# Eight routed experts summed by TensorE with an identity instead of by VectorE

## The chip, the cores and the metric

The kernel runs on the 8 cores of one Trainium2 chip as one program. Each core takes one of 2 sequences and computes it as far as its own block of 128 tokens needs; it writes 128 of the 1024 output rows. The time is the device time of the slowest core in microseconds (us); lower is better. PE is TensorE, DVE VectorE, ACT ScalarE, POOL GpSimd and SP SyncE. SBUF is the on-chip working memory, PSUM the memory into which TensorE writes and adds.

## What is computed

A decoder layer: a state-space mixer, a cross attention, and a block with routed attention and a mixture of experts, each followed by a layer norm over 128 channels. The change touches only the end of the last block:

```
hs  = x + attn_out
n2  = layernorm(hs, ln2_w, ln2_b)
rw2 = gating(n2, moe_sim, moe_gates)             # tokens x 8 experts
inter   = gelu(einsum('btc,eci->btei', n2, w1))
moe_out = einsum('btei,eic,bte->btc', inter, w2, rw2)
ffn = hs + moe_out
x   = layernorm(x + ffn)                         # the output
```

For one core that is `x3 = layernorm(hx + sum over e of rw2[:, e] * down_e)`, where `hx = x + hs` and `down_e = gelu(n2 @ w1[e]) @ w2[e]`, each 128 tokens x 128 channels in 32-bit floats.

## The kernel before

The program is written out by hand, one instruction list for each engine, with semaphores between them; nothing is scheduled by a tool. An instruction's place in its engine's list is its place in the code. PSUM is one tensor `ps` of 8 banks of 512 floats a partition; the trace calls every bank `ps`. `prod` is a buffer of the mixer that is used again under the name `xe` (four pieces of 512 columns); `late` is one that holds `inter`, `att_own` and `rw_own`; `const` holds the identity `ident`; the trace shows `x3` as `x`.

The work at the end of a core's program, in order:

- Line 1312 (DVE) multiplies the attention output with the routing weights, 4 experts in one instruction of 128x512, twice. Line 894 (PE) then sums 8 products of 128x128 with `w_o` in one PSUM bank (`O_BANK`): the first 4 wait for the first of the two multiplies, the last 4 for the second. Line 1318 (DVE) reads the sum into `hs`.
- A layer norm gives `n2`; line 1322 makes `hx`, line 900 transposes `n2`, line 905 multiplies it with `w1`, lines 911 and 912 with the router, and line 1584 (ACT) applies the gelu.
- Lines 1186 to 1229 (DVE, with POOL for a root and an exponential) compute the routing weights `rw_moe`.
- Line 917 (PE) multiplies `inter` with `w2`: 8 experts, each 128x128, 4 to a PSUM bank (`DOWN_BANKS`). `down_psum` counts the two banks.
- Lines 1336 and 1338 (DVE) weigh and add the experts one by one into two running sums, `x3p` (which begins with `hx`) and `x3q`; each step waits for the sum of two steps before by `acc_done`. Line 1341 adds the two.
- The last layer norm: line 1080 takes statistics, 1083 gathers them, 1092 adds the epsilon, POOL's line 1652 takes the root, line 1098 applies it, and line 389 (SP) sends `x3` out.

PE writes a 32-bit product of 128x128 as two instructions in the trace, each with its own load of the stationary operand (shown as PEld). `fill` puts products on PE whose results nobody reads.

Of the kernel before, what the change touches and what calls it, by code (L numbers as in the profile page):

```python
# [19 lines left out]
ALU = mybir.AluOpType  # L20
# [3 lines left out]
P = 128  # L24
# [24 lines left out]
E = 8  # L49
# [56 lines left out]
def decoder_layer(nc, a, out):  # L106
    with ExitStack() as ctx:
        def sb(name, shape, dt=F32):
            return ctx.enter_context(nc.sbuf_tensor(name, shape, dt))
# [4 lines left out]
        ps = ctx.enter_context(nc.psum_tensor("ps", [P, 8, 512], F32))  # L114

        def bank(i, rows=P):
            return ps[0:rows, i, :]
# [8 lines left out]
        def cst(name, rows=P):  # L126
            return const[0:rows, AT[name][0]:AT[name][1]]

        ident = cst("ident")
# [84 lines left out]
        mv = sb("mv", [P, KH, 2])  # L214
        mv2 = sb("mv2", [P, HALVES, KH, 2])
        var_eps = sb("var_eps", [P, 2 * KH])
        rstd = sb("rstd", [P, 2 * KH])
# [27 lines left out]
        hx = sb("hx", [P, C])  # L245
# [3 lines left out]
        rw_moe = sb("rw_moe", [P, 1, E])  # L249
        x3p = sb("x3p", [P, C])  # L250
        x3q = sb("x3q", [P, C])
        euler = sb("euler", [P, E])
        x3 = sb("x3", [P, C])
# [20 lines left out]
        xe = prod[:].rearrange("p i (n h) t -> p (i n) h t", h=HV)  # L274
# [47 lines left out]
        def spread_bank(g):  # L322
# [5 lines left out]
        A_SC, ATT, O_BANK = 5, 0, 1  # L328
        UP_BANKS, DOWN_BANKS = (2, 5), (3, 4)
# [15 lines left out]
            "x2own_ready", "rwbown_psum", "rwown_ready", "xeown_ready", "aq_psum", "aq_ready", "as_psum", "amax_ready",  # L345
            "aexp_done", "arw_ready", "apT_psum", "apT_ready", "att_psum", "attown_ready", "o_psum", "hs_ready", "acc_done",
            "n2_ready", "n2T_psum", "n2T_ready", "n2sq_ready", "hx_ready", "h_psum", "inter_ready", "down_psum",
            "x3_ready", "stored", "expa_ready")}

        block = ctx.enter_context(nc.Block())  # L350

# [41 lines left out]
        def _(pe):  # L393
# [521 lines left out]
            for e in range(E):  # L915
# [3 lines left out]
                if e % EP == EP - 1:  # L919
                    mm.then_inc(s["down_psum"], 1)  # L920

        @block.vector
        def _(dve):
            chain = [0]

            def link(ins):

                chain[0] += 1
                ins.then_inc(s["dve_chain"], 1)
                dve.wait_ge(s["dve_chain"], chain[0])  # L930
# [145 lines left out]
            def norm_stats(blocks, mv_, twice=False):  # L1076

                n = len(blocks)
                for k, block_ in enumerate(blocks):
                    last = dve.bn_stats(stats[:, k, :], block_)  # L1080
                link(last)
                for k in range(n):
                    last = dve.bn_aggr(mv_[:, k, :], stats[:, k, :])
                link(last)

                if roots[0]:
                    dve.wait_ge(s["rstd_ready"], roots[0])
                if roots[0] > HALVES:
                    dve.wait_ge(s["resid_ready"], min(roots[0] - HALVES, HALVES))
                if twice:  # L1090
                    dve.tensor_scalar(var_eps[:, n:2 * n], mv_[:, :, 1], 1.0 + LN_EPS, LN_EPS ** 2, ALU.mult, ALU.add)
                dve.tensor_scalar(var_eps[:, 0:n], mv_[:, 0:n, 1], LN_EPS, None, ALU.add).then_inc(s["var_ready"], 1)  # L1092
                roots[0] += 1

            def norm_apply(dst, src, mv_, r, ready):
                dve.wait_ge(s["rstd_ready"], roots[0])
                for k, (d_, s_) in enumerate(zip(dst, src)):
                    last = dve.tensor_scalar(d_, s_, mv_[:, k, 0:1], r[:, k:k + 1], ALU.subtract, ALU.mult)
                last.then_inc(s[ready], 1)
# [163 lines left out]
            EP = E // 2  # L1263
# [26 lines left out]
            for k in range(K):  # L1290
                block_ = nT[:, P * k:P * (k + 1)]
                if k:
                    dve.wait_ge(s["nTown_ready"], k)
                    ins = dve.scalar_tensor_tensor(nT_own[:], block_, is_own[:, k:k + 1], nT_own[:], ALU.mult, ALU.add)
                else:
                    ins = dve.tensor_scalar(nT_own[:], block_, is_own[:, k:k + 1], None, ALU.mult)
# [30 lines left out]
            gate_weights(2, 1, idle, ranked, rw_moe[:])  # L1327
            dve.wait_ge(s["hx_ready"], 1)

            for e in range(E):  # L1330
                dve.wait_ge(s["down_psum"], e // EP + 1)
                got, total = ps[:, DOWN_BANKS[e // EP], P * (e % EP):P * (e % EP) + P], (x3p, x3q)[e % 2][:]
                if e >= 2:
                    dve.wait_ge(s["acc_done"], e - 1)
                if e == 1:
                    ins = dve.tensor_scalar(total, got, rw_moe[:, 0, e:e + 1], None, ALU.mult)
                else:
                    ins = dve.scalar_tensor_tensor(total, got, rw_moe[:, 0, e:e + 1], total if e else hx[:], ALU.mult, ALU.add)
                ins.then_inc(s["acc_done"], 1)
            dve.wait_ge(s["acc_done"], E)  # L1340
            dve.tensor_tensor(x3p[:], x3p[:], x3q[:], ALU.add).then_inc(s["acc_done"], 1)
            dve.wait_ge(s["acc_done"], E + 1)
            norm_stats([x3p[:]], mv)
            norm_apply([x3[:]], [x3p[:]], mv, rstd, "x3_ready")

        @block.scalar
        def _(act):
# [428 lines left out]
```

## Time and profile before

| what | us |
|---|---|
| median of 3 runs (lowest to highest) | 173.17 (173.07 to 173.5) |
| the profiled execution | 172.72 |
| its span, the slowest core (of 8 cores: 167.6 to 170.9) | 170.9 |
| busy in the span: PE, DVE, ACT, POOL | 132.4, 120.2, 74.5, 68.2 |
| DVE lines 1336 and 1338, start of the first to start of the statistics of line 1080 | 2.52 |

The span is from the first to the last instruction of the slowest core; the profiled execution's own time is 1.8 us longer than its span. Times in the rows below are from the start of the span.

### The profile page before, as it was taken

How to read it: one execution, taken by the hardware profiler on the slowest of the kernel's cores; microseconds unless marked ns; L12 is line 12 of the kernel's file. 1: busy time of each engine (PE TensorE's matmuls, PEld its weight loads, DVE VectorE, ACT ScalarE, POOL GpSimd, SP SyncE). 2: the span in 40 equal slices, each digit the busy share in tenths (PEclk: the TensorE clock that was granted, in tenths of full speed). 3: DMA queues.
4: the chain of work that ended last, by engine and by line, in shares of the span. 5: the costliest groups of instructions: out<-in, count | busy, mean ns of one | idle time of the engine just before them, and what ended most of it. 6: DMA issues, size and time to landing. Idle time of an engine off the chain costs nothing.

```text
span 170.9 us, 2348 instructions; the slowest of 8 cores (167.6 to 170.9 us)
## 1 busy us (share of the span) xinstructions
PE 132.4 (77%) x807; PEld 85.7 (50%) x807; DVE 120.2 (70%) x218; ACT 74.5 (44%) x166; POOL 68.2 (40%) x67
## 2 busy tenths in 40 slices
PE   7569994579959559679677779778799699999960
PEld 6357682325323222255223267447468478876650
DVE  0258699957999989999999992993693755025373
ACT  0005889787953784553702046464502112170310
POOL 1035104996939456654767410062035700000321
PEclk9957998589978987999999999999999969999997
DMA  3899980000000000000000000000000000000000
GB/s 94 224 245 224 256 224 1 0 0 2 2 0 0 0 0 0 0 0 4 2 0 0 0 0 4 0 2 4 0 2 4 0 0 0 4 0 0 0 0 17
DMA packets 9518, 5.62 MB, mean 33 GB/s; under 512 B 840, under 2 KB 9173, under 8 KB 9506
## 3 DMA queue, kind: packets, MB, share of 16 engines
q1 hardware_dynamic: 9506, 5.47, 12.5%
q8 instruction: 6, 0.10, 0.2%
q14 instruction: 6, 0.05, 0.1%
HBM read 5.40 MB, written 0.07 MB: 32 GB/s over the span
## 4 chain that ended last, share of the span: by engine, by line
DVE 36%; PE 31%; issue 11%; ACT 9%; POOL 6%; DMA 4%; SPq 1%; DVEq 1%; POOLq 0%; ACTq 0%
DVE states L1059 13%; DVE ps L1033 7%; DMA x<-in_x 4%; PE ps L788 4%; PE ps L798 4%; PE ps L429 3%; ACT decay L1418 3%; PE ps L439 2%; PE ps L681 2%; PE ps L779 2%; POOL prod L1641 2%; POOL soft L1641 1%; DVE xs_max L1144 1%; PE ps L894 1%; PE ps L524 1%
## 5 line engine op out<-in xcount | busy, mean ns | idle before, releaser
L524 PE MATMUL ps<-prod,const 128*128 128x512 f32 x60 | 32.8, 674 | 2.9 <-POOL prod L1641 2.8
L1641 POOL TENSOR_TENSOR prod<-states,c_rep 128x1024 f32<-128x1024 f32 x10 | 23.7, 2370 | 18.1 <-DVE states L1059 16.4
L1059 DVE TENSOR_TENSOR_SCAN states<-decay,ps 128x1024 f32<-128x1024 f32 x11 | 25.1, 2286 | 4.0 <-ACT carry L1430 2.8
L1652 POOL TENSOR_TENSOR rstd<-var_eps,minus_half 128x2 f32<-128x2 f32 (+1 forms) x6 | 3.9, 654 | 52.8 <-DVE var_eps L1092 52.8
L1033 DVE TENSOR_TENSOR ps<-du,ps 128x1024 f32<-128x1024 f32 x16 | 19.6, 1228 | 1.0
L1418 ACT ACTIVATE decay<-delta,neg_a 128x255 f32<-128x255 f32 x44 | 18.6, 496 | 0.6 <-DVE delta L993 0.6
L524 PEld LDWEIGHTS ps<-prod,const 128*128 128x128 f32 x60 | 11.6, 210 | 14.6 <-issue 9.8
L498 PE MATMUL ps<-bc_parts,sel 96*128 96x256 bf16 x32 | 6.5, 287 | 12.0 <-DVE ps L1033 12.0
L1641 POOL TENSOR_TENSOR prod<-states,late 128x1024 f32<-128x1024 f32 x5 | 11.8, 2350 | 8.6 <-DVE states L1059 8.5
L498 PEld LDWEIGHTS ps<-bc_parts,sel 96*128 96x128 bf16 x32 | 2.6, 98 | 22.5 <-issue 22.0
L1059 DVE TENSOR_TENSOR_SCAN states<-late,ps 128x1024 f32<-128x1024 f32 x5 | 11.4, 2286 | 0.7 <-DVE ps L1041 0.6
L1437 ACT ACTIVATE c_rep<-ps 128x512 f32<-128x512 f32 x11 | 6.5, 592 | 9.1 <-PE ps L509 9.1
L429 PE MATMUL ps<-xsT,conv_k 128*128 128x256 f32 x32 | 9.9, 472 | 0.0
L798 PEld LDWEIGHTS ps<-w_v,prod 128*128 128x128 f32 x64 | 9.0, 209 | 0.6 <-issue 0.2
L788 PE MATMUL ps<-prod,w_k 128*128 128x256 f32 x32 | 9.3, 414 | 0.0
L798 PE MATMUL ps<-w_v,prod 128*128 128x128 f32 x64 | 9.2, 294 | 0.0
L1418 ACT ACTIVATE late<-delta,neg_a 128x255 f32<-128x255 f32 x20 | 8.5, 497 | 0.0
L429 PEld LDWEIGHTS ps<-xsT,conv_k 128*128 128x128 f32 x32 | 7.7, 249 | 1.4
L1271 DVE TENSOR_TENSOR prod<-nT,ps 128x512 f32<-128x512 f32 x8 | 5.4, 682 | 4.2 <-PE ps L779 4.2
L404 PE MATMUL ps<-pick_bf,ident_bf 128*128 128x512 bf16 x30 | 8.3, 379 | 0.0
L1484 ACT ACTIVATE xp<-xp 128x1232 f32<-128x1232 f32 x4 | 4.9, 1228 | 6.8 <-DVE xp L1155 6.8
L509 PE MATMUL ps<-bc_parts,sel 96*128 96x256 bf16 x32 | 6.7, 294 | 1.1 <-ACT late L1437 1.1
(246 smaller groups left out, 261.7 us busy)
## 6 DMA issues: line engine op xcount, KB each, us to landing
w<-in_L_ffn_w SPq DMA_DIRECT2D x2, 512.0 KB, 7.4
conv_k<-in_L_attn_conv_k SPq DMA_DIRECT2D x1, 512.0 KB, 4.9
w_k<-in_L_ffn_k_proj SPq DMA_DIRECT2D x1, 512.0 KB, 6.9
w_v<-in_L_ffn_v_proj SPq DMA_DIRECT2D x1, 512.0 KB, 8.8
w_q<-in_L_ffn_q_proj SPq DMA_DIRECT2D x1, 512.0 KB, 9.1
w_o<-in_L_ffn_o_proj SPq DMA_DIRECT2D x1, 512.0 KB, 7.7
const<-in_consts SPq DMA_DIRECT2D x1, 258.0 KB, 5.7
x<-in_x SPq DMA_DIRECT2D x2, 128.0 KB, 4.4
```

What stands on the lines that cost most here:

```text
L404: pe.matmul(bank(at), ident_bf[:], pick_bf[:].rearrange("p k t -> p (k t)"), start=True, stop=True)
L429: mm = pe.matmul(ps[:, conv_bank(hf, g), conv_col(hf, g):conv_col(hf, g) + TH], conv_k[:, t, P * g:P * g + P], xsT[:, g, TH * hf + t:TH * ...
L498: mm = pe.matmul(ps[:, u % 2, TH * i:TH * (i + 1)], sel32[:, 2 * m + i, :], bc_parts[:, hf, :], start=True, stop=True)
L509: mm = pe.matmul(ps[:, C_BANK, TH * i:TH * (i + 1)], sel32[:, NS + 2 * m + i, :], bc_parts[:, hf, :], start=True, stop=True)
L524: mm = pe.matmul(bank(y_bank(hf)), ident, products_of[u][:, HV * i:HV * (i + 1), :], start=(m == 0 and i == 0), stop=(m == PAIRS - 1 and i ...
L788: mk = pe.matmul(ps[:, K_BANKS[hf], 0:TH], w_k[:, e, :], xe[:, g % 4, i, :], start=(e == 0), stop=(e == E - 1), skip_group_check=True)
L798: mv_ = pe.matmul(ps[:, V_BANKS[hf], P * k:P * (k + 1)], xe[:, g % 4, i, P * k:P * k + P], w_v[:, e, :], start=(e == 0 and k == 0), stop=( ...
L1033: dve.tensor_tensor(d_bu.rearrange("p (n h) t -> p n h t", n=2), du[:, hf].unsqueeze(1).to_broadcast([P, 2, HV, TH]), halves_of(u % 2).uns ...
L1059: dve.tensor_tensor_scan(states[:, u % 2].rearrange("p q t -> p (q t)"), decay[u % 3].rearrange("p q t -> p (q t)"), d_bu.rearrange("p q t ...
L1418: act.activation(decay[u % 3][:, q, 1:], delta[:, hf, h, 1:], ACT.Exp, scale=neg_a[:, h, n:n + 1]).then_inc(s["decay_ready"], 1)
L1437: act.activation(c_rep[u % 3].rearrange("p n t -> p (n t)"), bank(C_BANK), ACT.Copy).then_inc(s["crep_ready"], 1)
L1641: pool.tensor_tensor(products_of[u].rearrange("p (n h) t -> p n h t", n=2), states[:, u % 2].rearrange("p (n h) t -> p n h t", n=2), c_rep ...
```

## The change

VectorE multiplies the four experts of one PSUM bank with their weights in one instruction of 128x512, twice, and writes them to `xe`. TensorE adds: first `hx`, then the eight weighted blocks, each as a product with the identity, all in `O_BANK`. The last layer norm's statistics and its application read that bank.

```
+            pe.wait_ge(s["hx_ready"], 1)
+            pe.matmul(ps[:, O_BANK, 0:P], ident, hx[:], start=True, stop=False)
+            for j in range(2):
+                pe.wait_ge(s["acc_done"], j + 1)
+                for e in range(EP):
+                    mm = pe.matmul(ps[:, O_BANK, 0:P], ident, xe[:, j, e // 2, P * (e % 2):P * (e % 2) + P], start=False,
+                                   stop=(j == 1 and e == EP - 1))
+            mm.then_inc(s["x3_psum"], 1)
...
-            for e in range(E):
-                dve.wait_ge(s["down_psum"], e // EP + 1)
-                got, total = ps[:, DOWN_BANKS[e // EP], P * (e % EP):P * (e % EP) + P], (x3p, x3q)[e % 2][:]
-                if e >= 2:
-                    dve.wait_ge(s["acc_done"], e - 1)
-                if e == 1:
-                    ins = dve.tensor_scalar(total, got, rw_moe[:, 0, e:e + 1], None, ALU.mult)
-                else:
-                    ins = dve.scalar_tensor_tensor(total, got, rw_moe[:, 0, e:e + 1], total if e else hx[:], ALU.mult, ALU.add)
-                ins.then_inc(s["acc_done"], 1)
-            dve.wait_ge(s["acc_done"], E)
-            dve.tensor_tensor(x3p[:], x3p[:], x3q[:], ALU.add).then_inc(s["acc_done"], 1)
-            dve.wait_ge(s["acc_done"], E + 1)
-            norm_stats([x3p[:]], mv)
-            norm_apply([x3[:]], [x3p[:]], mv, rstd, "x3_ready")
+            for j in range(2):
+                dve.wait_ge(s["down_psum"], j + 1)
+                dve.tensor_tensor(xe[:, j].rearrange("p i (e c) -> p (i e) c", c=P),
+                                  bank(DOWN_BANKS[j]).rearrange("p (e c) -> p e c", e=EP),
+                                  rw_moe[:, 0, EP * j:EP * (j + 1)].unsqueeze(2).to_broadcast([P, EP, P]),
+                                  ALU.mult).then_inc(s["acc_done"], 1)
+            dve.wait_ge(s["x3_psum"], 1)
+            total = ps[:, O_BANK, 0:P]
+            norm_stats([total], mv)
+            norm_apply([x3[:]], [total], mv, rstd, "x3_ready")
```

On TensorE the rows at the end of its program, as a difference (an `x8` is eight products; each row's bracket is what it waits for):

```order
 L404 MATMUL ps<-pick_bf,ident_bf 128x512 x3
 L917 MATMUL ps<-w_2,late 128x128 [waits inter_ready] x8
+L923 MATMUL ps<-hx,const 128x128 [waits hx_ready]
+L927 MATMUL ps<-prod,const 128x128 [waits acc_done]
+L927 MATMUL ps<-prod,const 128x128 x3
+L927 MATMUL ps<-prod,const 128x128 [waits acc_done]
+L927 MATMUL ps<-prod,const 128x128 x3
 L107 UNCONDITIONAL_BRANCH
```

Nine products stand behind line 917, where the program ended before; the second and the sixth of them wait for VectorE.

On VectorE the end of the program before, from the seventh and eighth of the eight weighing steps to the output's last step (the first six stand ahead of these, in the same two forms but for the first two, which begin the sums):

```order
L1338 SCALAR_TENSOR_TENSOR x3p<-ps,rw_moe,x3p 128x128 [waits acc_done,down_psum]
L1338 SCALAR_TENSOR_TENSOR x3q<-ps,rw_moe,x3q 128x128 [waits acc_done,down_psum]
L1341 TENSOR_TENSOR x3p<-x3p,x3q 128x128 [waits acc_done]
L1080 BN_STATS stats<-x3p 128x6 [waits acc_done]
L1083 BN_AGGR mv<-stats 128x2 [waits dve_chain]
L1092 TENSOR_SCALAR var_eps<-mv 128x1 [waits resid_ready,rstd_ready,dve_chain]
L1098 TENSOR_SCALAR x3<-x3p,mv,rstd 128x128 [waits rstd_ready]
```

And the same place in the program now, up to the output's last step:

```order
L1238 TENSOR_TENSOR rw_moe<-g_w,g_rs 128x8 [waits dve_chain]
L1341 TENSOR_TENSOR prod<-ps,rw_moe 128x512 [waits down_psum,hx_ready,dve_chain]
L1341 TENSOR_TENSOR prod<-ps,rw_moe 128x512 [waits down_psum]
L1089 BN_STATS stats<-ps 128x6 [waits x3_psum]
L1092 BN_AGGR mv<-stats 128x2 [waits dve_chain]
L1101 TENSOR_SCALAR var_eps<-mv 128x1 [waits resid_ready,rstd_ready,dve_chain]
L1107 TENSOR_SCALAR x3<-ps,mv,rstd 128x128 [waits rstd_ready]
```

Two multiplies stand where nine instructions stood, and the statistics wait for TensorE, where they waited for VectorE's own last addition.

## Rows read from the trace of the kernel before

**Rows 1.** The chain that ended last, its end: start us, us, what.

```profile
163.67 4.29 issue
```

**Rows 2.** Timeline, 162.4 to 169.3: start us, us, engine, line, operation, output<-inputs.

```profile
163.11 1.95 PE L917 MATMUL ps<-w,late 128*128 128x128 f32 x16
...
164.69 0.35 DVE L1338 SCALAR_TENSOR_TENSOR x3p<-ps,rw_moe,hx 128x128 f32<-128x128 f32 x1
...
166.51 0.34 DVE L1338 SCALAR_TENSOR_TENSOR x3q<-ps,rw_moe,x3q 128x128 f32<-128x128 f32 x1
...
167.21 0.29 DVE L1080 BATCH_NORM_STATS2 stats<-x3p 128x6 f32<-128x128 f32 x1
...
168.57 0.35 DVE L1098 TENSOR_SCALAR x<-x3p,mv,rstd 128x128 f32<-128x128 f32 x1 [0.66 <-POOL rstd L1652]
```

**Rows 3.** Timeline, 153.7 to 157.2: the attention's weighing and sum.

```profile
153.73 1.28 DVE L1312 TENSOR_TENSOR late<-late,ps 128x512 f32<-128x512 f32 x2 [2.46 <-PE ps L888]
...
154.47 2.05 PE L894 MATMUL ps<-w_o,late 128*128 128x128 f32 x16 [0.35 <-DVE late L1312]
...
156.66 0.35 DVE L1318 SCALAR_TENSOR_TENSOR hs<-ps,a_rec,x_own 128x128 f32<-128x128 f32 x1 [1.65 <-PE ps L894]
```

**Rows 4.** By line, single instructions: ns min/median/max, first and last start us.

```profile
L1312 DVE TENSOR_TENSOR late<-late,ps x2: 679/684/690, 153.7 to 154.3; 128x512 f32<-128x512 f32 x2
...
L894 PE MATMUL ps<-w_o,late x16: 275/275/377, 154.5 to 156.3; 128*128 128x128 f32 x16
L917 PE MATMUL ps<-w,late x16: 272/275/275, 163.1 to 164.8; 128*128 128x128 f32 x16
```

**Rows 5.** Timeline, near 62.5: the mixer's sums by the identity, behind POOL's `prod`.

```profile
62.46 0.30 PEld L524 LDWEIGHTS ps<-prod,const 128*128 128x128 f32 x2 [0.69 <-POOL prod L1641]
62.46 3.16 PE L524 MATMUL ps<-prod,const 128*128 128x512 f32 x4 [0.41 <-POOL prod L1641]
```

**Rows 6.** Timeline, 158 to 161: `hx`, and VectorE released by a single wait on TensorE.

```profile
158.77 0.28 DVE L1322 TENSOR_TENSOR hx<-hs,x_own 128x128 f32<-128x128 f32 x1
...
160.38 0.36 PE L912 MATMUL ps<-ones,n2sq 128*128 128x1 f32 x2
...
160.78 0.16 DVE L1186 TENSOR_SCALAR g_ss<-ps 128x1 f32<-128x1 f32 x1 [1.72 <-PE ps L912]
```

**Rows 7.** By line, a wide multiply with weights spread along the columns.

```profile
L1155 DVE TENSOR_TENSOR xp<-ps,xs_max x4: 1430/1438/1441, 96.5 to 114.3; 128x1232 f32<-128x1232 f32 x4
```

**Rows 8.** By line, layer norm steps that read PSUM (`ps`) and SBUF (`x3p`).

```profile
L1080 DVE BATCH_NORM_STATS2 stats<-ps x4: 272/280/298, 80.4 to 100.8; 128x6 f32<-128x128 f32 x4
...
L1080 DVE BATCH_NORM_STATS2 stats<-x3p x1: 295/295/295, 167.2 to 167.2; 128x6 f32<-128x128 f32 x1
...
L1098 DVE TENSOR_SCALAR x<-ps,mv,rstd x4: 385/401/402, 89.1 to 103.1; 128x128 f32<-128x128 f32 x4
...
L1098 DVE TENSOR_SCALAR x<-x3p,mv,rstd x1: 346/346/346, 168.6 to 168.6; 128x128 f32<-128x128 f32 x1
```

**Rows 9.** By line, four transposes with the identity: one instruction each.

```profile
L882 PE MATMUL ps<-const,late x4: 272/273/280, 151.2 to 151.5; 128*128 128x128 f32 x4
```

**Rows 10.** Stretches of core 3: us, busy us (instructions) of five engines, granted clock, DMA.

```profile
137.90:140.00 2.10, 2.10 (x9) 1.80 (x9) 1.65 (x5) 0.00 (x0) 0.00 (x0) 0.58 0.00 0
...
163.10:165.10 2.00, 1.95 (x17) 1.75 (x15) 1.30 (x9) 0.00 (x0) 0.57 (x1) 1.00 0.00 0
165.10:167.00 1.90, 0.00 (x0) 0.00 (x0) 1.87 (x8) 0.00 (x0) 0.00 (x0) 1.00 0.00 0
```

**Rows 11.** The same of core 5, around and behind its last product (161.7).

```profile
161.80:164.70 2.90, 0.00 (x0) 0.00 (x0) 2.65 (x11) 0.00 (x0) 0.04 (x1) 1.00 0.01 3
164.70:167.20 2.50, 0.00 (x0) 0.00 (x0) 0.35 (x1) 0.00 (x0) 0.51 (x1) 0.52 0.09 26
```

**Rows 12.** Timelines: four products (8 instructions) of line 798, at two places.

```profile
133.55 1.05 PE L798 MATMUL ps<-w_v,prod 128*128 128x128 f32 x8
...
139.28 1.91 PE L798 MATMUL ps<-w_v,prod 128*128 128x128 f32 x8
```

More of the change, by code:

```diff
@@ L347, in decoder_layer @@
             "n2_ready", "n2T_psum", "n2T_ready", "n2sq_ready", "hx_ready", "h_psum", "inter_ready", "down_psum",
-            "x3_ready", "stored", "expa_ready")}
+            "x3_psum", "x3_ready", "stored", "expa_ready")}
         block = ctx.enter_context(nc.Block())
```

## The prediction

> **What bounds the kernel now.** All eight cores run the same list, and the time is that of the slowest, core 3, with a span of 170.9 us. First the chain that ended last, at its end: from 163.67 it has one piece of 4.29 us called "issue" [rows 1], that is, time in which it could not name a releaser. So the timeline of that stretch has to say what ran. It shows VectorE busy almost without a gap: the first weighing step starts at 164.69, the eighth at 166.51, and the layer norm's statistics at 167.21 [rows 2]. Between 165.10 and 167.00 VectorE is busy for 1.87 of 1.90 us, and TensorE, ACT and POOL for nothing [rows 10]. TensorE's last product ran from 163.11 to 165.06 in the group of line 917 [rows 2], and its first bank was full before 164.69, or VectorE would have waited there. So VectorE alone sets the end in this stretch. The start to start time that the change replaces is 167.21 - 164.69 = 2.52 us; what stands behind it (statistics, POOL's root, application, the output's DMA) stays and moves with it.
>
> **What goes and what comes.** Nine VectorE instructions go. Their pace is (166.51 - 164.69) / 7 = 0.26 us a step [rows 2]. Two multiplies of 128x512 come on VectorE, nine products of 128x128 on TensorE, and one handover each way. The kernel has a twin of the new sequence some 11 us earlier: line 1312 weighs four experts at a time, twice, from PSUM, and line 894 sums eight 32-bit products in the same bank behind it, four after each multiply [rows 3]. I price the new stretch from that twin, step by step.
>
> *To TensorE's first product.* The first multiply has the same waits as the first weighing step before, so it starts at 164.69 too. In the twin, 0.74 us pass from the first multiply's start (153.73) to the first product (154.47) [rows 3]. Here the weights are spread along the columns and the PSUM operand comes first; a multiply of that form took 1438 ns for 1232 columns [rows 7], no more for each column than the twin's, so I keep 0.74. TensorE starts at 165.43.
>
> *The sum.* The twin's eight products are 16 instructions and take 2.05 us [rows 3, 4]. Line 917 has the same 16 in 1.95 [rows 2]: its first took 275 ns, the twin's first 377 [rows 4], since the load of the stationary operand had not run ahead. In the new sum the stationary operand is always the identity, which might be loaded ahead of the wait. The mixer's sums by the identity speak against it: load and product both started at 62.46, when POOL's data came [rows 5]. So 2.05, with 1.95 as the lower bound. TensorE ends at 167.48. The second multiply does not hold it up: in the twin both multiplies take 1.28 [rows 3], so here it is done at 165.97, while the first four products, at half of 2.05, last until about 166.45. The second multiply needs the second bank, full at 165.06, and would not start before about 165.28 anyway (1.28 less the 0.69 of one multiply [rows 4], behind 164.69), so 0.2 us of cover is left there.
>
> *The residual's product* costs nothing where it stands: `hx` has been there since 159.05 [rows 6]. Line 917's instructions start 0.11 us apart (1.95 less the last one's 0.275, over 15 [rows 2, 4]), the last at 164.8 [rows 4]; the residual's two follow at 164.9 and 165.0 and end at about 165.3, before TensorE is wanted at 165.43. Without this cover of 0.1 us, 0.22 would be added.
>
> *Back to VectorE.* A single wait on TensorE released VectorE 0.04 us after the product's end (160.38 + 0.36 = 160.74, to 160.78) [rows 6]. In the twin 0.14 passed (156.52 to 156.66) [rows 3], but line 1318 waits on three semaphores. The new statistics wait on one: 0.04, with 0.14 as the upper bound. They start at 167.52 instead of 167.21: 0.31 later. By the twin alone, 2.93 us from 153.73 to 156.66, it would be 0.41 later; with 1.95 for the sum 0.21.
>
> *Reading PSUM.* Behind this wait stand, on VectorE, the rest of the layer norm, then POOL's root and SP's output; all move by the same. Two of these steps now read PSUM. The statistics took 280 ns from PSUM and 295 from SBUF, the application 401 and 346 [rows 8]: together 0.04 more. The Trainium skill, "Perfetto Trace Analysis", section "Optimizing Scalar/DVE Operations", gives VectorE an access overhead of about 60 ns on SBUF and about 125 on PSUM; by that, as an estimate, both steps would cost 65 ns more each, 0.13 in all, and the forecast would be 0.44 later and not 0.35. The rows of this kernel are the nearer measure, and the statistics among them show no surcharge at all.
>
> *Sum:* 0.31 + 0.04 = 0.35 us later, between 0.21 + 0.04 = 0.25 and 0.41 + 0.04 = 0.45. The profiled execution's own 172.72 would be 173.07. It lies 0.45 below the median of the runs, 173.17; I put the same shift on the median: **173.5 us**. That is 0.2% and less than the 0.3% (0.5 us) that a measurement of this kernel can tell from no change, since the three runs alone spread over 0.43 us.
>
> What the change saves on VectorE is real (2.52 us become 1.28 of work), but the sum cannot finish with VectorE: eight products in 2.05 us are slower than eight weighing steps at 0.26, because the second half of them no longer lies beside any multiply.
>
> **Rivals.**
>
> *The multiplies set the end, not TensorE (faster side or even).* If TensorE kept up with VectorE, only the last four products would lie behind the second multiply: 164.69 + 1.28 + 0.05 of handover = 166.02, then four products, 1.05 us for the 8 instructions at the full clock [rows 12], then 0.04: statistics at 167.11, 0.10 earlier, less the 0.04 for PSUM: 173.1. For it: nothing that the rows show, as the first four products (about 1 us) are longer than the 0.59 us from one multiply's end to the other's. The point from which it decides is a product below 0.15 us.
>
> *The saving on VectorE comes through (faster).* Were a product with the identity one instruction, as the transposes with the identity are (4 instructions for 4 [rows 9]), the first four would take 0.45 and hide, and the last four, behind 166.02, would be done in 0.7: statistics at 166.78, 0.43 earlier, less 0.04: 172.8. Against it: the mixer's two sums by the identity are four instructions of the same 32-bit kind [rows 5], two for a product. The Trainium skill, "VectorE: DVE Perf Modes", section "The TRN2 errata", says that an instruction's fixed cost is paid once for a wide tile and again for each narrow one, and advises tiles of 512 elements; that speaks for this case. Of the fixed cost the rows agree: eight narrow steps at 0.26, two wide multiplies in 1.28.
>
> *TensorE at its low clock (slower).* In one stretch (137.90 to 140.00) the granted clock was 0.58, much of it at the lower level of 1.2 GHz, and the same 8 instructions took 1.91 instead of 1.05 [rows 10, 12]. For 16 that adds 2 x 0.86 = 1.7: 175.2. It decides if the clock falls before 167.5. Against it: here the clock is full from 163.10 to 167.00 though TensorE does nothing from 165.06 on [rows 10]; on core 5 it was full until 164.70, 2.9 us after its last product, and fell then [rows 11]. In the new kernel TensorE is idle for under 0.4 us.
>
> *The covers of 0.1 and 0.2 us are gone (slower).* If the second bank or the residual's product is late by more than its cover, the sum starts or continues later, by at most the residual's 0.22: 173.7.
>
> **How the numbers follow.** The twin is the same sequence in size, type and clock, so the forecast has 0.78. The multiplies as the bound 0.07, the saving coming through 0.04, the low clock 0.05, the lost covers 0.06. The forecast's own bounds (173.4 to 173.6) with the spread of the runs around their median (0.10 below, 0.33 above) give 173.3 to 173.95; the range reaches down over the first two rivals, with the same spread, and up to that end: 172.9 to 174.0. It leaves out the low clock and tails of the others, under 2 in 10. Faster by over 0.3% is the saving coming through with a favourable spread: 0.04. Slower by over 0.3% are the low clock, half of the lost covers, and a fifth of the forecast's share, since 0.35 is not far from 0.5: 0.05 + 0.03 + 0.16 = 0.24. The rest, 0.72, is the same.
>
> **What would show it.** In the new profile VectorE should show two multiplies of about 0.68 us with starts 0.6 apart, then an idle time of about 1.5 us, put down to TensorE. TensorE should show 18 instructions behind line 917: two at about 165.0, and 16 over 2.05 us from 0.74 after the first multiply's start. From there to the statistics: 2.83 in all, where 2.52 were. The application should take about 0.40. Wrong would be: 9 instructions on TensorE, a gap among the 16, a granted clock under 1 there, or another time anywhere ahead of 164.69, which nothing in this change touches.

## The result and the profile after

The changed kernel is slower: 173.87 us median where the kernel before has 173.07 (19 runs each), a ratio of 1.0051 with a 95% interval of 1.0027 to 1.0074. Forecast were 173.5 and a step of 0.35 us. The time lies in the range given, the direction is the forecast's, but the step is larger than forecast, and larger than the 0.3% under which I had put most of the chance (0.72; slower by more than that had 0.24). Ratios here and below leave out executions in which a die ran at a lower clock, so a median over all runs need not give the same.

Where the time goes in the tail can be read to the hundredth, since that stretch is the same on all eight cores within 0.01 us. The slowest core's timeline (start us, us, engine, line, operation), the lines that answer to [rows 2]:

```profile
163.76 1.95 PE L917 MATMUL ps<-w,late 128*128 128x128 f32 x16
...
165.34 1.29 DVE L1341 TENSOR_TENSOR prod<-ps,rw_moe 128x512 f32<-128x512 f32 x2
...
165.54 0.39 PE L923 MATMUL ps<-hx,const 128*128 128x128 f32 x2
166.09 1.86 PEld L927 LDWEIGHTS ps<-prod,const 128*128 128x128 f32 x16 [0.35 <-DVE prod L1341]
166.09 2.05 PE L927 MATMUL ps<-prod,const 128*128 128x128 f32 x16 [0.16 <-DVE prod L1341]
168.18 0.30 DVE L1089 BATCH_NORM_STATS2 stats<-ps 128x6 f32<-128x128 f32 x1 [1.55 <-PE ps L927]
...
169.54 0.41 DVE L1107 TENSOR_SCALAR x<-ps,mv,rstd 128x128 f32<-128x128 f32 x1 [0.66 <-POOL rstd L1656]
169.98 0.36 SPq L389 DMA_DIRECT2D out_y<-x  x1
```

From the first multiply to the statistics 168.18 - 165.34 = 2.84 us pass; before, from the first weighing step, 2.52 [rows 2]. VectorE works for 1.29 of them and then waits 1.55 for TensorE: the saving is there and is waited away. TensorE has no gap in its 16 instructions. From the statistics to the output's DMA 1.80 us pass, where 1.73 did (167.21 to 168.94); the kernel before has its DMA here:

```profile
168.94 0.36 SPq L389 DMA_DIRECT2D out_y<-x  x1
```

So the tail from the first multiply to that DMA is 4.64 us where it was 4.25: 0.39 longer.

The stretches of the same core, in the columns of [rows 10], show that the clock has no part in the tail:

```profile
163.70:165.70 2.00, 2.00 (x20) 1.97 (x18) 1.24 (x8) 0.00 (x0) 0.62 (x1) 1.00 0.00 0
165.70:168.10 2.40, 2.24 (x19) 1.90 (x17) 0.93 (x2) 0.00 (x0) 0.00 (x0) 1.00 0.03 7
```

The granted clock is 1.00, the higher level, in both, and TensorE, which was idle in the second stretch before, is now the busy engine.

Theory 1: the eight 32-bit products are the bound of the new stretch, and the tail's 0.39 us is what the change costs. Rival A: something outside the tail costs as much again, since 0.8 us were measured. Rival B: it is the handovers between the engines that cost, not the products.

### The profile page after: what moved, and what is told of

Same layout as the page of the kernel before. It is cut to its first block, busy times and chain, and to the rows that moved or that the text cites. A ratio compares the mean times of both kernels' runs of the same rounds, so it can differ in the third digit from the quotient of the medians.

```text
span 171.9 us, 2365 instructions; the slowest of 8 cores (166.7 to 171.9 us)
## 1 busy us (share of the span) xinstructions
PE 135.2 (79%) x819; PEld 88.5 (51%) x825; DVE 119.1 (69%) x211; ACT 74.6 (43%) x166; POOL 69.1 (40%) x67
## 4 chain that ended last, share of the span: by engine, by line
DVE 36%; PE 30%; issue 11%; ACT 9%; POOL 6%; DMA 4%; SPq 1%; DVEq 1%; POOLq 0%; ACTq 0%
DVE states L1068 13%; DVE ps L1042 7%; DMA x<-in_x 4%; PE ps L798 4%; PE ps L788 4%; PE ps L429 3%; ACT decay L1422 3%; PE ps L439 2%; PE ps L681 2%; PE ps L779 2%; POOL prod L1645 2%; POOL soft L1645 1%; DVE xs_max L1153 1%; PE ps L894 1%; PE ps L524 1%
```

## The experiments

Below, "the stretch" is the time from the first weighing instruction to the statistics (2.52 us before, 2.84 in the changed kernel), and "the tail" from the same start to the output's DMA (4.25 and 4.64). Rows are from the slowest core's timeline of each kernel.

**The price of the products, alone.**

```
-        dve.tensor_tensor(xe[:, j]..., ALU.mult)            # 32 bits
+        dve.tensor_tensor(xe16[:, EP * j:EP * (j + 1), :], ..., ALU.mult)   # bf16
...
-        mm = pe.matmul(ps[:, O_BANK, 0:P], ident, xe[...], start=False, ...)
+        mm = pe.matmul(ps[:, O_BANK, 0:P], ident_bf[:], xe16[:, EP * j + e, :], start=False, ...)
```

> The changed kernel, but VectorE writes the weighted experts rounded to 16 bits (bf16) and TensorE adds them by a 16-bit identity; the residual stays in 32 bits. It rounds the experts' outputs, which the reference does not. Theory 1 (the price of the 32-bit products, two instructions of 0.11 us each, sets the end): the first four products hide beside the second multiply, and the last four follow it at 1.33 us with about 0.5 us; the statistics start 1.8 to 2.1 us after the first multiply, against 2.84 in the changed kernel and 2.52 before; 0.2 to 0.4% faster than the kernel before. Rival B (the handovers between the engines set it, not the products): 2.5 or more, no faster than the kernel before.

```profile
165.25 1.29 DVE L1342 TENSOR_TENSOR xe<-ps,rw_moe 128x512 bf16<-128x512 f32 x2
...
166.00 0.40 PE L928 MATMUL ps<-xe,ident_bf 128*128 128x128 bf16 x4 [0.17 <-DVE xe L1342]
166.59 0.40 PE L928 MATMUL ps<-xe,ident_bf 128*128 128x128 bf16 x4 [0.20 <-DVE xe L1342]
167.03 0.30 DVE L1090 BATCH_NORM_STATS2 stats<-ps 128x6 f32<-128x128 f32 x1 [0.49 <-PE ps L928]
```

One instruction for a product, 0.40 us for four, and TensorE now waits for VectorE before each group. The stretch is 167.03 - 165.25 = 1.78 us, just under the lower end expected, and the tail 3.58 (its DMA is issued at 168.83). The multiplies (1.29 us again), the handovers and their number are those of the changed kernel; only the type and with it the products differ. Rival B falls. The time is 0.9958 of the kernel before (0.9933 to 0.9984), about what a tail that is 0.67 us shorter (3.58 for 4.25) gives. This version is faster than the kernel before and, as the two intervals against that kernel lie apart, than the changed one, at the price of experts rounded to 16 bits.

**An earlier start, one handover more.**

```
+        PIECES = ((0, 2), (2, 4), (4, 8))
...
+            for j, (first, last) in enumerate(PIECES):      # one multiply and one count of acc_done each
```

> The changed kernel with the multiplies cut in pieces of 2, 2 and 4 experts, so that the first product can start earlier. Theory 1: TensorE runs without a gap from its first product, so the whole stretch moves with the start: first product at 0.47 us instead of 0.74, statistics at 2.57 instead of 2.84 after the first multiply; VectorE's extra instruction costs nothing. Rival B (each handover costs the end something): 2.84 or more, as there is one handover more. In total time under 0.2% either way.

```profile
164.61 1.35 DVE L1343 TENSOR_TENSOR prod<-ps,rw_moe 128x256 f32<-128x256 f32 x3
...
165.09 2.09 PE L930 MATMUL ps<-prod,const 128*128 128x128 f32 x16
167.21 0.30 DVE L1091 BATCH_NORM_STATS2 stats<-ps 128x6 f32<-128x128 f32 x1 [1.25 <-PE ps L930]
```

TensorE starts 0.48 us after the first multiply, and the stretch is 2.60: it moves with TensorE's start, but for 0.04 in the sum (2.09 for 2.05). Two of its times count for a ratio, 172.99 and 173.52, too few to tell so small a step.

**The residual's product, without its cover.**

```
-            pe.matmul(ps[:, O_BANK, 0:P], ident, hx[:], start=True, stop=False)     # ahead of the eight
+            mm = pe.matmul(ps[:, O_BANK, 0:P], ident, hx[:], start=False, stop=True)   # behind them
```

> The changed kernel with the residual's product moved behind the eight. Theory 1 (ahead of the sum it was hidden): 0.22 us more, statistics 3.06 us after the first multiply instead of 2.84. Rival (it was not hidden where it stood): 2.84 again.

```profile
164.29 1.29 DVE L1341 TENSOR_TENSOR prod<-ps,rw_moe 128x512 f32<-128x512 f32 x2
165.04 2.05 PE L925 MATMUL ps<-prod,const 128*128 128x128 f32 x16 [0.38 <-DVE prod L1341]
166.93 0.39 PE L928 MATMUL ps<-hx,const 128*128 128x128 f32 x2
167.35 0.30 DVE L1089 BATCH_NORM_STATS2 stats<-ps 128x6 f32<-128x128 f32 x1 [1.77 <-PE ps L928]
```

The stretch is 3.06, as expected: 0.22 for one more product on the path. So it was hidden where it stood, ahead of the sum. (Its one time, 172.98, is within the spread of the runs; the step shows only in the trace.)

**Reading PSUM, alone.** The kernel before, with its last addition written to PSUM:

```
-            dve.tensor_tensor(x3p[:], x3p[:], x3q[:], ALU.add).then_inc(s["acc_done"], 1)
+            total = ps[:, O_BANK, 0:P]
+            dve.tensor_tensor(total, x3p[:], x3q[:], ALU.add).then_inc(s["acc_done"], 1)
```

> The kernel before with its last addition written to PSUM, so that the last layer norm reads PSUM as in the changed kernel; nothing else is changed. Theory 1 (reading PSUM costs the application 0.06 us and the statistics next to nothing): from the statistics to the output's DMA 1.80 us instead of 1.73, with an application of 0.41 instead of 0.35. Rival, by the Trainium skill's page Perfetto Trace Analysis, section Optimizing Scalar/DVE Operations (65 ns more for each access to PSUM): 1.86.

```profile
167.60 0.30 DVE L1080 BATCH_NORM_STATS2 stats<-ps 128x6 f32<-128x128 f32 x1
...
168.97 0.41 DVE L1098 TENSOR_SCALAR x<-ps,mv,rstd 128x128 f32<-128x128 f32 x1 [0.66 <-POOL rstd L1653]
169.41 0.36 SPq L389 DMA_DIRECT2D out_y<-x  x1
```

From the statistics to the DMA 1.81 us, with the application at 0.41: the changed kernel's 1.80 and short of the rival's 1.86. The surcharge is 0.07 to 0.08, nearly all in the application. One time: 173.18.

**TensorE busy in the tail, without a part in it.** The kernel before with nine products that nobody waits for:

```
+            pe.wait_ge(s["hx_ready"], 1)
+            for e in range(E + 1):
+                pe.matmul(ps[:, O_BANK, 0:P], ident, hx[:], start=(e == 0), stop=(e == E))
```

> The kernel before with nine products of hx with the identity behind line 917, whose sum nobody reads; VectorE's sum as before. Theory 1 (the new stretch at the end of the program costs about 0.4 us, and what the measured ratio has above that is spread from the loading phase): the stretch from the first weighing step to the statistics stays 2.52 us, and the time is that of the kernel before within 0.3%. Rival A (a longer TensorE program, or TensorE working in the tail, costs time outside that stretch): 0.2 to 0.3% slower, 0.4 us, with the stretch unchanged.

```profile
165.93 0.35 DVE L1342 SCALAR_TENSOR_TENSOR x3p<-ps,rw_moe,hx 128x128 f32<-128x128 f32 x1
166.13 2.17 PE L924 MATMUL ps<-hx,const 128*128 128x128 f32 x18
...
168.44 0.29 DVE L1084 BATCH_NORM_STATS2 stats<-x3p 128x6 f32<-128x128 f32 x1
```

The stretch is 2.51, the tail 4.25, and the ratio 1.0001 (0.9976 to 1.0026). Nine products more in TensorE's program and its work beside VectorE cost the tail nothing. In the time they cost nothing that can be measured; but the interval reaches to 1.0026, so the ratio alone speaks against rival A's 0.2 to 0.3% in this form and does not exclude it.

**The same kernels again**, for what is left of rival A: the changed kernel twice more, and the kernel before against itself, none of them edited.

> The changed kernel once more, unaltered. Theory 1 (the tail costs 0.39 us, which the trace shows as 4.64 instead of 4.25 us from the first weighing step to the output's DMA, and nothing else changed): a ratio of 1.0022, so an interval that reaches below 1.0027. Rival A (something outside the tail costs another 0.4 us): 1.005 again, with 1.0022 outside the interval.

> The changed kernel a third time, unaltered. Theory 1 (the tail's 0.39 us is all there is, and the rest of the two measured ratios, 1.0051 and 1.0042, is chance in the loading phase): 1.0022, and the mean of the three ratios nearer to it. Rival A (another 0.4 us ahead of the tail, on every run): about 1.0046 again.

> The kernel before, unaltered, timed against itself. Both theories: a ratio of 1.000; how far it lies from that tells how much a ratio of this kernel can be off by chance. Within 0.1%: the intervals can be taken as they stand; beyond 0.2%: an extra 0.2% in the changed kernel's ratio says nothing.

The changed kernel's ratios are 1.0042 (1.0017 to 1.0068) and 1.0028 (1.0004 to 1.0053). The kernel before against itself gives 0.9992 (0.9964 to 1.0021), within the 0.1% up to which the intervals were to be taken as they stand. The tail's 0.39 us alone would be 1 + 0.39 / 173.1 = 1.0023. Both new intervals hold it, the first one, from 1.0027 on, does not, and all three ratios lie above it. The tail of the repeats is the changed kernel's within 0.01 us:

```profile
165.31 1.29 DVE L1341 TENSOR_TENSOR prod<-ps,rw_moe 128x512 f32<-128x512 f32 x2
...
168.15 0.30 DVE L1089 BATCH_NORM_STATS2 stats<-ps 128x6 f32<-128x128 f32 x1 [1.55 <-PE ps L927]
```

So 0.39 us is shown in the trace, and another 0.3 us (the three ratios' mean, 1.0040, is 0.7 us) is not in the tail. Where the slowest core's tail starts tells nothing of it: 165.34, 164.61 and 165.31 in the three profiles of the changed kernel, 164.69 twice in those of the kernel before, and 165.93 in the one with idle products, whose ratio was 1.000. The record of the single executions tells more, as it has the spans of all eight cores beside each time. Each time on record is longer than its longest span, which ends with that core's last instruction. For the executions that the ratios use, and for the profiles' DMA packets of the kind "instruction", which by their name bring pieces of an instruction list (8 or 16 KB each):

| kernel | executions | time less longest span, mean (lowest to highest), us | cores of 8 with such a packet behind the last instruction |
|---|---|---|---|
| before (three series and the one against itself) | 65 | 1.79 (1.74 to 1.84) | 0 and 0, in two profiles |
| before, with idle products | 9 | 1.84 (1.75 to 1.93) | 0 |
| changed, sum in 16 bits | 9 | 1.92 (1.79 to 2.30) | 0 |
| before, reading PSUM | 1 | 1.78 | 0 |
| changed, residual last | 1 | 1.88 | 0 |
| changed (three series) | 36 | 2.20 (1.81 to 3.77) | 6, 6 and 6, in three profiles |
| changed, in pieces | 2 | 2.31 (1.99 and 2.62) | 8 |

The longest span itself grew from 171.29 to 171.62 on average, by 0.33 (give or take 0.2), which the tail's 0.39 covers. The other 0.4 us lie outside the spans, and unevenly: 15 of the 36 executions have more than 2.1 there, none of the 65 has more than 1.84. So rival A holds: something outside the tail costs as much again, on average, and the nine products in TensorE's program alone do not bring it (1.84). What the traces show out there are late instruction packets. In the kernel before, the slowest core's last one starts 3.46 us ahead of the end of its span. In the second and third profile of the changed kernel it starts 1.11 and 1.04 us behind that end; in the first it starts 4.92 ahead, and that execution has the smallest excess of the three, 1.9 us against 2.3 and 2.0. That the program's end waits for these packets is not shown; no run moved them by themselves.

**The adding shared out.** What the runs above point to: fewer 32-bit products, an earlier start, and the layer norm back on SBUF.

```
+        PIECES = ((0, 2), (2, 5))                       # multiplied wide, added by TensorE with the residual
...
+            for e in range(PIECES[-1][1], E):           # experts 5 to 7: weighed and added by VectorE into x3q
...
+            dve.tensor_tensor(x3p[:], ps[:, O_BANK, 0:P], x3q[:], ALU.add).then_inc(s["acc_done"], 1)
```

> The adding is shared out: VectorE multiplies experts 0 and 1, then 2 to 4, in two wide instructions, TensorE adds those five and the residual in 32 bits, and VectorE meanwhile weighs and adds experts 5 to 7 one by one and last adds TensorE's sum; statistics and application read SBUF again. Theory 1 (the 32-bit products are the bound, at 0.22 us an expert, so fewer of them and an earlier start end sooner): TensorE done at 1.85 us, VectorE's last addition at 2.0, statistics 2.3 us after the first multiply, against 2.52 before and 2.84 in the changed kernel; 0.2 us or 0.1% faster than the kernel before. Rival B (the handovers between the engines are the cost): 2.6 or more, slower than the kernel before.

```profile
165.18 0.96 DVE L1343 TENSOR_TENSOR prod<-ps,rw_moe 128x256 f32<-128x256 f32 x2
...
165.66 1.47 PE L930 MATMUL ps<-prod,const 128*128 128x128 f32 x10
166.05 0.34 DVE L1348 TENSOR_SCALAR x3q<-ps,rw_moe 128x128 f32<-128x128 f32 x1
166.43 0.74 DVE L1351 SCALAR_TENSOR_TENSOR x3q<-ps,rw_moe,x3q 128x128 f32<-128x128 f32 x2
167.23 0.29 DVE L1355 TENSOR_TENSOR x3p<-ps,x3q 128x128 f32<-128x128 f32 x1
167.56 0.29 DVE L1091 BATCH_NORM_STATS2 stats<-x3p 128x6 f32<-128x128 f32 x1
```

The stretch is 2.38, 0.14 shorter than before and 0.46 shorter than in the changed kernel; 0.08 more than expected, as TensorE needed 1.47 us instead of 1.38 (1.85 less 0.47) and VectorE's dependent steps 0.38 to 0.42 each. In time it is 1.0016 (0.999 to 1.0042): no gain over the kernel before is shown, and 0.14 us is below what these runs can tell. Here too the time exceeds the longest span by more, 2.15 us on average against 1.80 in the kernel before beside it, and all eight cores have an instruction packet behind their last instruction.

## Why the prediction was right or wrong

*The bound.* That VectorE alone set the end before, and TensorE's sum does now, held: 1.55 us of waiting on line 927, and the 16-bit sum takes 1.06 us out of the stretch (2.84 to 1.78) with everything else in place.

*To the first product* 0.74 was forecast from the twin [rows 3]; 166.09 - 165.34 = 0.75. *The sum* 2.05, measured 2.05: the load did wait with the product, as in [rows 5], although the residual's product had just used the same identity. *Back to VectorE* 0.04: 166.09 + 2.05 = 168.14 to 168.18. The stretch is 2.84 for 2.83.

*The residual's product* was hidden, by the cover named: it ended at 165.93, 0.16 before TensorE was wanted (0.1 was forecast). Without cover it cost the 0.22 forecast.

*Reading PSUM* was mis-sized: 0.04 was forecast, 0.07 measured. The term that missed is the statistics: taken as 15 ns shorter from the median of four that run in pairs [rows 8], they were not (0.30 and 0.29); the application took 0.41, 0.06 more. With the stretch 0.32 longer for 0.31, this puts the tail at 0.39 for the 0.35 forecast. The Trainium skill, "Perfetto Trace Analysis", section "Optimizing Scalar/DVE Operations", would have given 0.13 for the two; the rows agree with it for the application and not for the statistics.

*The rivals.* The clock stayed at its higher level. The multiplies did not set the end in 32 bits; in 16 bits they do, with TensorE waiting 0.17 and 0.20 for them. The Trainium skill, "VectorE: DVE Perf Modes", section "The TRN2 errata", advises the wide tile. The rows agree as far as VectorE's own time goes (1.29 us of work where 2.52 were, the additions gone too). That saving did not reach the end.

*The size in the time is where the forecast failed:* 0.35 us was to be too little to tell from no change, and the three comparisons gave 0.3 to 0.5%, 0.7 us on average. The tail's missing 0.04 us is a small part of that. The step that failed is the one from the trace to the time: "I put the same shift on the median" takes the time beyond the span as fixed, at the 1.8 us that the kernel before has, and it grew by 0.4 us on average. Why it grew is open. That 173.87 still lies in the range is luck: the 0.33 us which the spread of three runs had added at the upper end made room for a cost that the sum did not have. The sign "another time anywhere ahead of 164.69" could not be read from single profiles, as the cores reach the tail up to 5.3 us apart.

## What to carry to other kernels

A sum that is moved from VectorE to TensorE in 32 bits is paid at two instructions a product: 0.22 us a block of 128x128 here, against 0.26 for weighing and adding the block on VectorE. So it gains only as far as it runs beside the multiplies, and what comes behind the last multiply is on the path. Look for a twin of the new sequence elsewhere in the same trace, and price the handovers and the sum from it together. With an effect of 0.2%, judge what a change does to a stretch by the trace, which repeats it to 0.01 us. The total can still differ by what lies outside the span: compare the time less the longest span of both kernels before the step in the trace is put on the time.

## What had not been expected of the hardware

The eight cores run the tail alike to 0.01 us and yet reach it up to 5.3 us apart (159.85 to 165.14 at the router's last step in the changed kernel's profile). Two things make this up. Of the two cores named, the slow one is 3.7 us behind by the end of the loading (line 969 starts at 19.44 and at 15.75), and loses another 1.6 later: from the first router's line 1240 to the attention's line 1314 it takes 27.51 us and the fast one 25.89, and from 139 to 142 its granted clock was 0.51, the lower level, where the fast one's was 1.00. In all eleven profiles the slowest core has the longer of these two times, 27.5 to 28.2. So the slowest core's time carries a spread ten times the effect of this change.

The time of a program also holds some 1.8 to 2.2 us outside its slowest core's span, and a change at the program's end moved it. And the pieces of 2, 2 and 4 experts cost TensorE only 0.04 us for one more wait within its sum.
